# A mixture-of-experts and state-space kernel: the first tile's gather is put ahead of the tile table, and mask, zero-row and weight work is reordered

**Profile.** One profiled execution on the slowest core, in us unless ns is written; L12 is line 12 of the kernel. 1 busy time (PEld: TensorE's weight loads), 2 busy tenths in 40 slices (PEclk: granted clock), 3 DMA queues, 4 the chain that ended last, 5 costly groups with the idle time before them and its releaser, 6 DMA issues.

```text
span 658.6 us, 15995 instructions
## 1 busy us (share of the span) xinstructions
PE 589.5 (90%) x4597; PEld 492.7 (75%) x4598; DVE 505.6 (77%) x971; ACT 336.9 (51%) x637; POOL 460.4 (70%) x629
## 2 busy tenths in 40 slices
PE   2988778888679989898998999999999999999994
PEld 1665555566558879787786889898778989897983
DVE  5889889999999598869676676767667676766672
ACT  5776859836778736454243343533444444344340
POOL 1999887940268428888888777778668787876453
PEclk9988769888999999999999999999999999999998
DMA  8984766717310134232222112122112112210100
GB/s 316 412 345 156 239 243 203 281 57 225 128 49 24 44 125 135 72 123 65 80 65 80 58 58 74 49 78 72 49 31 76 54 50 68 75 44 25 52 29 2
DMA packets 33587, 72.63 MB, mean 110 GB/s; under 512 B 6519, under 2 KB 19088, under 8 KB 33552
## 3 DMA queue, kind: packets, MB, share of 16 engines
q1 hardware_dynamic: 21488, 46.67, 20.0%
q0 software_dynamic: 11232, 25.20, 12.5%
q10 hardware_dynamic: 832, 0.31, 0.2%
HBM read 50.64 MB, written 27.00 MB: 118 GB/s over the span
## 4 chain that ended last, share of the span: by engine, by line
PE 60%; DVE 19%; issue 10%; POOL 5%; ACT 3%; DMA 1%; DVEq 0%; POOLq 0%; SPq 0%; ACTq 0%
PE ps_bu L862 8%; PE ps_bu L861 8%; PE ps_bu L860 8%; PE ps_t L836 4%; PE ps_y L837 4%; PE ps_y L838 4%; PE ps_y L836 4%; PE ps_t L838 4%; PE ps_t L837 4%; PE ps_bu L693 2%; POOL out L452 2%; PE ps_t L675 2%; ACT area L525 2%; PE ps_y L707 2%; DVE ring L1295 2%
## 5 line engine op out<-in xcount | busy, mean ns | idle before, releaser
L860 PE MATMUL ps_bu<-area,ring 128*128 x624 | 170.1, 273 | 2.7 <-issue 2.5
L862 PE MATMUL ps_bu<-area,ring 128*128 x624 | 170.1, 273 | 2.3 <-issue 2.3
L861 PE MATMUL ps_bu<-area,ring 128*128 x624 | 170.1, 273 | 1.8 <-issue 1.7
L1295 DVE SCALAR_TENSOR_TENSOR ring<-ring,h_scale 128x512 f16<-128x512 f32 x156 | 118.2, 758 | 5.5
L452 POOL DMA_INDIRECT out<-ring,idx_b x78 | 95.7, 1227 | 19.0 <-issue 14.8
L638 ACT ACTIVATE ring<-ps_t,b1t,inv_in 128x256 f32<-128x256 f32 x156 | 79.0, 560 | 54.3 <-PE ps_t L838 43.3
L638 ACT ACTIVATE ring<-ps_y,b1t,inv_in 128x256 f32<-128x256 f32 x156 | 77.7, 562 | 53.3 <-PE ps_y L838 31.0
L1292 DVE TENSOR_SCALAR ring<-ring,h_scale 128x512 f16<-128x512 f32 x156 | 79.7, 511 | 31.8 <-ACT ring L638 21.9
L437 POOL DMA_INDIRECT work<-xn_rows,idx_x x78 | 84.3, 1081 | 25.5 <-issue 23.3
L462 POOL DMA_INDIRECT work<-base_rows,idx_b x78 | 88.4, 1133 | 18.0 <-issue 16.0
L385 POOL TENSOR_TENSOR small<-ones 128x1 f32<-128x1 f32 x156 | 48.0, 307 | 67.5 <-PE ps_num L820 26.5
(11 more groups left out here) (272 smaller groups left out, 1074.1 us busy)
## 6 DMA issues: line engine op xcount, KB each, us to landing
ring<-L_ffn_W SPq DMA_DIRECT2D x14, 1024.0 KB, 6.4
xn_rows<-area SPq DMA_DIRECT2D x8, 1024.0 KB, 8.6
base_rows<-area SPq DMA_DIRECT2D x8, 1024.0 KB, 6.5
area<-L_attn_u SPq DMA_DIRECT2D x7, 1024.0 KB, 18.1
work<-L_ffn_W SPq DMA_DIRECT2D x4, 1024.0 KB, 12.0
area<-L_ffn_W SPq DMA_DIRECT2D x2, 1024.0 KB, 5.6
work<-xn_rows,idx_x POOLq DMA_INDIRECT x78
work<-base_rows,idx_b POOLq DMA_INDIRECT x78
```

Source lines behind the costliest of these rows:

```text
L860: t.matmul(dst, hh, wh, start=(c == 0), stop=False)
L861: t.matmul(dst, hh, wl, start=False, stop=False)
L862: last = t.matmul(dst, hl, wh, start=False, stop=(c == C - 1))
L1295: v.scalar_tensor_tensor(out=hlo[p][:, cs], in0=h32[:, cs], scalar=h_scale[:, bass.ds(e, 1)], in1=hhi[p][:, cs], op0=ALU.mult, op1=ALU.sub ...
```

**Starting point.**

| what | value |
|---|---|
| time, median of 3 runs | 660.66 us (655.96 to 661.68) |
| profiled execution: time, span | 660.28 us, 658.6 us |
| PE / DVE / ACT / POOL busy | 90% / 77% / 51% / 70% |
| PE busy in 150 to 210 us | 47.9 of 60 us |
| PE busy in 210 to 350 us | 130.5 of 140 us |
| PE busy in 400 to 600 us | 196.6 of 200 us |
| DVE busy in 170 to 210 us | 38.8 of 40 us |
| PE idle before a transpose, waiting for gathered rows, 260 to 310 us | 1.6 us in 2 waits |

**Reference program.**

```python
xn = _layernorm(x)
# attention part: h_t = lam * h_{t-1} + B xn_t ; y = C h + D * xn
aff   = num / (x_norm * w_norm + 1e-09)
cap   = floor(S * sigmoid(aff.mean() - affinity_threshold))      # clipped to 4..S
tcr   = one_hot(argmax(softmax(aff)), E)                         # the row's expert
ecr   = (ranks < cap)                                            # kept by this expert
masks = tcr * ecr
def body(acc, expert):
    W1e, b1e, W2e, b2e, me = expert
    xi = inputs * me[..., None]
    h  = gelu(xi @ W1e + b1e)                  # 256 -> 1024
    return acc + (h @ W2e + b2e)               # 1024 -> 256; a zero row still adds gelu(b1) @ W2 + b2
out = x + y + sum over the experts
```

**Change tried.**

- On DVE the table of the tiles' experts (`tile_expert`) is built after the row indices (`idx_all`) instead of before them; PE waits for it separately.
- The capacity's last six small operations go to POOL. The largest value of weight unit 12 becomes a sum on ACT; those of 14, 13 and 15 lie between the first tiles' work on DVE.
- POOL gathers the first four tiles with the indices read in place, without a copy; the eight additions of zero rows on POOL become one reduction and one addition on DVE (`zero_sum`).
- PE computes zero rows 4 and 5 ahead of most of the token matmuls, reads tile 0's weight address ahead, and transposes tile 1 in the middle of `up(0)`.
- `kept`, `kept_places`, `kept_mask` and the matching PE work move one tile later; ACT runs tile 2 inside the search. The first results follow `h_parts(4)` instead of `h_parts(3)`.
- The late weights are loaded earlier, and into alternating places. `out_scales` is split in two halves.

```diff
@@ sync: late weight loads
-            sp.wait_ge(s["slots_ok"], 1)
+            sp.wait_ge(s["g_pe"], E)
+            sp.wait_ge(s["wsum_ok"], UNITS)
             for n in range(EARLY, UNITS):
                 if n == EARLY + 1:
-                    sp.wait_ge(s["kept_inv"], 1)
+                    sp.wait_ge(s["slots_ok"], 1)
                 if n > EARLY + 1:
-                    sp.wait_ge(s["wlo_ok"], n - 1 if n == EARLY + 2 else n)
+                    sp.wait_ge(s["wlo_ok"], n - 1)
@@ gpsimd
+            pool.wait_ge(s["sig_ok"], 1)
+            link(g.tensor_scalar(cap, small[:, 18:19], float(S), None, ALU.mult))
...
+            g.tensor_scalar(cap, cap, 4.0, float(S), ALU.max, ALU.min).then_inc(s["cap_ok"], 1)
...
             gates = 0
-            for m in range(3):
+            for m in range(4):
                 gates = rows_in(m, m, gates)
-            for e in range(E):
-                add_zero_row(e)
...
-            for m in range(3, 5):
-                gates = step(m, m % 4, gates)
+            gates = out_and_base(-2, 0, 2, 0, gates)
+            gates = step(4, 0, gates)
@@ scalar
             a.activation(small[:, 62:63], lam_c, ACT.Gelu)
+            act.wait_ge(s["dx_ok"], 2 * B)
+            weight_sum(EARLY, junk_late)
...
                 if n == 5:
+                    act.wait_ge(s["scales_ok"], 1)
+                    step(0, 0)
                     zero_rows(2)
                     zero_rows(3)
-                if n == 6:
-                    act.wait_ge(s["wsum_ok"], UNITS)
-                    act.wait_ge(s["scales_ok"], 1)
-                    step(0, 0)
-                if n == 8:
+                if n == 7:
                     step(1, 1)
+                if n == 10:
+                    step(2, 0)
@@ tensor
             zero_row(3)
+            zero_row(4)
             tokens_of(0)
-            zero_row(4)
+            zero_row(5)
             for g in range(1, 4):
                 tokens_of(g)
             zero_row(6)
-            zero_row(5)
             zero_row(7)
...
                 if first == 0:
+
                     pe.wait_ge(s["rows_ok"], 1)
                     pe.wait_ge(s["base_ok"], B)
-                    pe.wait_ge(s["g_out"], PAIRS // 2)
-                up(j, p)
-                if first == 0:
+                    pe.wait_ge(s["g_out"], 1)
+
+                    def second_rows():
+                        pe.wait_ge(s["g_out"], 2)
+                        rows_t(1, 1, 0)
+                    up(0, 0, first_weights, second_rows)
+                else:
+                    up(j, p, up_weights(j))
+                if first == 3:
                     late_bounds()
-                if first == 3:
+                if first == 4:
+
+                    pe.wait_ge(s["wscale_ok"], EARLY + 1)
+                    rows_t(5, 1, 2)
                     kept_rows()
@@ vector
             v.tensor_copy(idx_all, iv).then_inc(s["idx_ok"], 1)
-            for n in (14, 12, 13):
-                largest(n)
+
+            tc = tcmp.rearrange("p (j e) -> p j e", e=E)
...
+            v.tensor_copy(tile_expert[:, :], te_f).then_inc(s["tiles_ok"], 1)
...
+            def zero_sum():
+
+                dve.wait_ge(s["g_out"], PAIRS // 2)
+                link(v.tensor_reduce(key_hi[:, 0:D], g_bc.rearrange("p (e d) -> p d e", e=E), AX.X, ALU.add))
+                v.tensor_tensor(c_bc[:, :], c_bc[:, :], key_hi[:, 0:D], ALU.add).then_inc(s["c_ok"], 1)
+
             tile_scales()
+            largest(14)
             x_low(0, 0)
-            largest(15)
+            largest(13)
+
+            x_low(1, 1)
+
+            dve.wait_ge(s["wsum_ok"], EARLY + 3)
+            h_parts(0, 0)
+            x_low(2, 0)
             low_part(10, raw[2])
             low_part(11, raw[3])
-
-            x_low(1, 1)
-            h_parts(0, 0)
-            late_scales()
-            x_low(2, 0)
+
+            dve.wait_ge(s["wlo_ok"], EARLY)
             h_parts(1, 1)
-            out_scales()
+            largest(15)
+            link(v.memset(inv_out[:, E // 2:E], 1.0))
+            out_scales(0, E // 2, EARLY)
             drained(0, 0)
             x_low(3, 1)
-            kept()
             h_parts(2, 0)
             drained(1, 1)
+            x_low(4, 0)
+            kept()
+            late_scales()
+            zero_sum()
+            h_parts(3, 1)
+
+            dve.wait_ge(s["f_yr"], 2)
+            out_scales(E // 2, E, EARLY + 1)
             kept_places()
-            x_low(4, 0)
-            h_parts(3, 1)
+            x_low(5, 1)
+            h_parts(4, 0)
             kept_mask()
             dve.wait_ge(s["mask_ok"], 1)
-            dve.wait_ge(s["c_ok"], E)
+            dve.wait_ge(s["c_ok"], 1)
             result(0, 0, 0)
             result(1, 1, 0)
             drained(2, 0)
```

More of the change, by code:

```diff
@@ L167, in moe_ssm_kernel @@
         b1_all = g_bc[:, UW // 2:UW // 2 + E * P]
+        junk_late = part(work, 3 * QD, UW // 2).bitcast(F16)
         raw_late = part(work, 4 * QD + E * D, UW)
         def late_at(n):
-            return part(area, (UNITS - 1) * UW, UW) if n == EARLY + 1 else raw_late
+            return part(area, (UNITS - 1) * UW, UW) if n % 2 == 0 else raw_late
         def raw_at(n):
@@ L339, in _ @@
             xn_store(7)
+            raw_in(12)
             base_store(6)
-            raw_in(12)
             raw_in(13)
@@ L399, in _ @@
                 last.then_inc(s["dx_ok"], 1)
+            pool.wait_ge(s["sig_ok"], 1)
+            cap, whole, over = small[:, 21:22], small[:, 17:18], small[:, 18:19]
+            link(g.tensor_scalar(cap, small[:, 18:19], float(S), None, ALU.mult))
+            link(g.tensor_copy(tmp_i[:, 0:1], cap))
+            link(g.tensor_copy(whole, tmp_i[:, 0:1]))
+            link(g.tensor_scalar(over, whole, cap, None, ALU.is_gt))
+            link(g.tensor_tensor(cap, whole, over, ALU.subtract))
+            g.tensor_scalar(cap, cap, 4.0, float(S), ALU.max, ALU.min).then_inc(s["cap_ok"], 1)
+            for i in range(8):
+                pool.wait_ge(xn_out[i], 16)
+            pool.wait_ge(s["y_ok"], B)
+            for p in range(2):
+                g.memset(xg[p], 0.0).then_inc(s["cleared"], 1)
             pool.wait_ge(s["low_ok"], 1)
@@ L407, in _ @@
             g.tensor_tensor(key_hi, key_hi, low_half, ALU.add).then_inc(s["key_lo_ok"], 1)
[L409 to L413, removed]
             gx, gb, sc = [s["gx0"], s["gx1"]], [s["gb0"], s["gb1"]], [s["sc0"], s["sc1"]]
[L417 to L421, removed]
             pool.wait_ge(s["cleared"], 2)
@@ L432, in rows_in @@
                 gate(gate_no)
-                g.tensor_copy(idx_x[:, 2 * r:2 * r + 2], idx_all[:, bass.ds(m * 2, 2)]).then_inc(s["ix"], 1)
-                pool.wait_ge(s["ix"], m + 1)
-                gate(gate_no + 1)
+                direct = isinstance(m, int) and m < 4
+                if not direct:
+                    g.tensor_copy(idx_x[:, 2 * r:2 * r + 2], idx_all[:, bass.ds(m * 2, 2)]).then_inc(s["ix"], 1)
+                    pool.wait_ge(s["ix"], m - 3)
+                    gate(gate_no + 1)
                 for h in range(2):
@@ L542, in high_part @@
                 act.wait_ge(s["wscale_ok"], min(n, EARLY) + 1)
+                if n == UNITS - 1:
+                    act.wait_ge(s["wlo_ok"], n)
                 home_free(act, n)
@@ L546, in zero_rows @@
             def zero_rows(i):
-                act.wait_ge(s["g_pe"], (6, 6, 7, 8)[i])
-                act.wait_ge(s["wsum_ok"], EARLY + 1)
+                act.wait_ge(s["g_pe"], (7, 7, 7, 8)[i])
+                act.wait_ge(s["wsum_ok"], EARLY + 2)
                 a.copy(g_bc[:, 2 * i * D:(2 * i + 2) * D], zero_out(i)).then_inc(s["g_out"], 1)
@@ L575, in _ @@
                 if b in SUMS:
-                    weight_sum(SUMS.index(b))
+                    weight_sum(SUMS.index(b), junk)
             a.activation(small[:, 62:63], lam_c, ACT.Exp)
@@ L640, in hidden @@
                     ins.then_inc(s["f_gelu"], 1)
+                    if qt == 1 and between:
+                        between()
             def step(j, p):
-                if isinstance(j, int) and j in (3, 4):
+                if isinstance(j, int) and j == 0:
+                    hidden(0, lambda: split_x(1, 1))
+                elif isinstance(j, int) and j in (4, 5):
                     hidden(j)
@@ L655, in _ @@
             find(key_hi, 16, s["lo_found"], second_half)
-            for j in range(2, PEEL):
+            for j in range(3, PEEL):
                 step(j, j % 2)
@@ L746, in zero_row @@
                 if e == 4:
-                    pe.wait_ge(s["places_ok"], 1)
+                    pe.wait_ge(s["counts_used"], 1)
                 for c in range(C):
@@ L807, in kept_slots @@
                 for i in range(T):
-                    last = t.matmul(ps_g[:, 0:NS], lo16[i // TG][:, i % TG, :], planes[i // TG][:, i % TG, :], start=(i == 0), stop=(i == T - 1))
```

(69 more changed lines are left out.)

35 lines of the change are left out of this document (11 added, 24 removed).

**Forecast.** Bounds: DVE and PE's zero rows at the start, then POOL's gathers and scatters behind the first result. Of 8 us gained at the start, 1 to 3 survive the later mask: 658.5 us, range 652 to 665.

**Outcome.** The kernel now needs 0.9% more time.

The changed kernel takes 663.35 us (median of 24 runs, 660.08 to 667.75), the kernel before 656.66 us in the same comparison (24 runs, 653.32 to 663.06): a ratio of 1.009, 95% interval 1.0066 to 1.0113. It is slower by 0.9%, about 5.9 us by this ratio; the two medians are 6.7 us apart. The forecast was 658.5 us and a small gain, counted from a time of about 660.5 us for the kernel before; the 24 runs put that kernel at 656.66 us.

A forecast was written before the change was run, and what follows sets the result against it.

The forecast's parts named there:

- The start: Before the first `up` matmul, on DVE and PE: 7 to 8 us less, putting `up(0)` near 189 us instead of 196.57.
- The mask comes one tile later: DVE up to the first result: 8 us sooner, 11 us later, less 3 us of waits; result unmoved, 246 to 248 us.
- The zero sum and the other work moved to that stretch: DVE ahead of the first result: a further tile's parts, the zero sum and a maximum to do, not sized singly.
- POOL's 40 us behind the first result are unchanged: POOL's gathers and scatters behind the first result: still 40 us, tile 9 near 290 us again, PE waiting there.
- 1 to 3 us survive: Whole kernel: of the 8 us, 1 to 3 remain, by POOL catching up a little and fewer idle gaps.
- The other side: First result at 250 us or later, POOL handing 3 us or more to PE: 664 us; slower by over 1%: 0.08.
- DVE is the full engine up to it: Stretch up to the first result: DVE is fully occupied, the reason given for a possible slip to 250 us or later.

**Why the prediction was wrong.**

The measured 663.35 us lies in the stated range of 652 to 665, near its upper end, but the forecast was 658.5 us and a small gain, and the kernel became 0.9% slower (ratio 1.009, interval 1.0066 to 1.0113).

**The main cause.** The tiles begin 7.5 us sooner, and the first finished result comes 5 us later; the time follows the result and not the start. The table shows it over eight kernels. Its second column is the distance on DVE from the start of the product of the router scores to the start of the first result's last addition, in one profiled execution each. The third column is of medians, with intervals of 0.2 to 0.4% to either side, so neighbouring rows are not told apart by it, but the ends are:

| kernel | first result, us after the router scores | ratio to before |
|---|---|---|
| mask work at its old place, no zero sum anywhere | 94.2 | 0.9946 |
| mask work at its old place, zero rows added on POOL | 97.5 | 1.0004 |
| before | 98.2 | 1 |
| mask work at its old place, zero sum on DVE | 98.3 | 1.0009 |
| changed, no zero sum anywhere | 98.9 | 1.0013 |
| changed, zero rows added on POOL | 101.1 | 1.0045 |
| before, with the zero sum on DVE | 102.5 | 1.0085 |
| changed | 103.1 | 1.009 |

From first to last row the result moves by 8.9 us and the ratio by 1.44%, which is 9.5 us of 657: about one for one. In the same eight profiled executions the input of the eleventh tile on DVE follows the first result by 64.6 to 67.1 us each time. The two kernels with no zero sum leave it out of their output, and stand here for their time alone. Four of the rows form a square, and the two parts add up in it: the mask work one tile later costs 4.8 us of the first result with the zero sum (103.1 - 98.3) and 4.7 without (98.9 - 94.2); the zero sum on DVE costs 4.2 (103.1 - 98.9) and 4.1 (98.3 - 94.2). Without both, everything else in the change brings the result 4.0 us sooner (98.2 - 94.2). The 4.9 us of the changed kernel split accordingly into 4.8 + 4.1 - 4.0.

Point by point:

- *The start, "7 to 8 us, `up(0)` near 189 us":* right. The first `up` matmul is at 189.06 us, 7.5 us sooner.
- *"The mask comes one tile later: 8 us sooner plus 11 us later, less some 3 us of waits, the first result at about 246 to 248 us, where it was":* this is the step that failed. Its last operation begins at 251.19 us, where it began at 245.96. Counting in tiles of PE was the mistake, since neither term exists in that form. Of the earlier start almost nothing reaches the mask. `kept`, the first piece of the mask work on DVE, needs the end of the search on ACT. With tile 2 run inside the search, which takes ACT 4.35 us, the last step of the search begins at 220.39 us, only 1.5 us sooner than before. `kept` stands behind the parts of tile 2 on DVE and begins at 222.99 us, where it began at 223.34. With the mask work put back by one tile, the last step of the search comes 4.5 us sooner and `kept` 5.7 us sooner. And the move does not cost 11 us, because between `kept` and the result DVE has the parts of two tiles either way. It costs 4.8 us.
- *The zero sum and the other work moved to that stretch:* named in the prediction among what DVE has to do ahead of the result, but given no size of its own. Measured 3.64 + 0.43 us for the sum, 1.4 us for the late scales, 0.8 us for half of the output scales. On POOL, before the change, the eight additions took 11.2 us, but in a stretch where nobody waited for them: with the additions taken off POOL and the zero sum put on DVE, and nothing else changed in the kernel before, `kept` began at the same distance from the router scores (75.6 us), the first result came 4.3 us later, and the time was 663.25 us, ratio 1.0085.
- *"POOL's 40 us behind the first result are unchanged, tile 9 lands near 290 us, and PE waits there":* right about POOL and about PE waiting, wrong about what PE waits for. POOL took 37.9 us from its first step behind the result to the second gather of tile 9, at 289.86 us, after 40.3 us before; PE was idle 11.3 of 42 us there, after 2.5 of 44. But 8.3 of the 11.3 us stand ahead of `down` (a tile's second product) and end when DVE has made the low half-precision part of its weights, which stands behind the results in DVE's list. Another 2.2 us are spent waiting for the gathered rows of an earlier tile, and none of the longest waits is for those of tile 9. The granted clock of PE was 0.92 there, after 1.00, an estimated 3 us more.
- *"1 to 3 us survive":* wrong, nothing survives. With the zero sum taken out and the mask work at its old place the kernel was 3.6 us faster than before (ratio 0.9946).
- *The other side, "the first result slips to 250 us or later and POOL hands it to PE, 664 us":* this is what happened, at 251.2 us and 663.35 us. That the time agrees so well is in part luck: 664 us was counted from about 660.5 us, a rise of 3.5 us, and the measured rise is 5.9 us from 656.66. "DVE is the full engine up to it" holds only from `kept` on. DVE was busy 38.8 of 40 us from 170 to 210 us and 16.5 of 17 from 230 to 247, but 13.3 of 20 from 210 to 230, where it waited 5.1 us for work that ACT had behind the search. So the list to add up was ACT's until the end of the search and DVE's from there.

Putting the additions back on POOL while DVE works recovers only part: 660.34 us with the mask work at its new place. The additions stretch DVE's operations: from 0.48 to 0.95 us and from 0.75 to 1.09 us where they met the parts of tile 3. The Trainium skill, page "SBUF — State Buffer", section "Who interferes with whom", says that GpSimd shares a pair of ports with VectorE. It says there that VectorE in a two-port mode contends with GpSimd, and that a VectorE instruction with two SBUF inputs contends with a GpSimd instruction that reads SBUF. The slowed rows agree with it: the 0.75 us operation has two SBUF inputs, and the 0.48 us one is a `tensor_scalar` from SBUF to SBUF, a kind that the page counts among those that can enter a two-port mode. Their stretching was measured; no row shows the mode or the port.

What stays open: the pauses of 2 to 5 us at single tiles, which lie behind the profiled spans being equal (658.6 and 658.7 us) where the medians differ by 6.7 us. No run here was made for them. It is also open how much of the time PE's waits for the late weights' low parts cost by themselves, since their places moved together with the mask work.

**What to carry to other kernels.**

Find the event that the saturated stretch behind it waits for, here the first finished result, and add up, engine by engine, what stands ahead of it; a gain at the start counts only if it reaches that event. Work moved off an idle engine onto the list of the engine that leads to the event costs its full length (4.1 us here, for work that had cost nothing in a gap of POOL). And a search or a scan on another engine can fix the date of the event, so ask first what releases it: whatever is put inside the search delays the event too (4.35 us of ACT for one tile here). Do not count in tiles.

**What was not expected of the hardware.**

- Two reductions of 2048 values for each partition on DVE took different times: 3.64 us for the zero rows, a sum to 256 values whose eight terms lie 256 values apart, and 2.29 us for the maximum over the values in order, to one value. Whether the stride, the 256 outputs or the operation costs the difference was not separated.
- The cast of the tile table, 39 values for each partition, took 2.11 us when POOL was in its own two-input addition and a memset at the time (179.02 to 181.20 us), and 0.18 us when POOL was issuing gathers. What looked like the cost of an operation was probably the cost of its moment: only the overlap in time is seen, and no run moved POOL's work alone.
- The eight additions of 256 columns on POOL took 11.21 us beside DVE's weight work before the change, and 8.06 to 8.07 us beside `kept` or the parts of tile 3 in the experiments.
